# Units and scores over 64 of 128 contraction rows, and PV in two parts, in an attention layer with eight experts

**Profiler page.** One profiled execution on the slowest core, in us unless ns is written; L12 is line 12 of the kernel. 1 busy time (PEld: TensorE's weight loads), 2 busy tenths in 40 slices (PEclk: granted clock), 3 DMA queues, 4 the chain that ended last, 5 costly groups with the idle time before them and its releaser, 6 DMA issues.

```text
span 297.7 us, 5818 instructions; the slowest of 8 cores (291.8 to 297.7 us)
## 1 busy us (share of the span) xinstructions
PE 278.3 (93%) x2246; PEld 206.2 (69%) x2246; DVE 210.9 (71%) x474; ACT 190.4 (64%) x390; POOL 118.0 (40%) x128
## 2 busy tenths in 40 slices
PE   8969969999999999999999989999899879979994
PEld 3565848677777777776777767776556679857882
DVE  6468977888788878888879898888010257646675
ACT  1435316666666766775857775676698858957880
POOL 5469910826801841661390490230140160004321
PEclk9998987999999999999999999999999999998999
DMA  4176938103004203302400600200320000090001
GB/s 126 51 169 128 245 63 175 37 2 106 2 0 126 79 2 102 102 3 55 150 2 2 203 0 2 79 3 0 81 70 2 0 2 1 4 266 17 0 2 35
DMA packets 8694, 18.58 MB, mean 62 GB/s; under 512 B 1743, under 2 KB 4528, under 8 KB 8666
## 3 DMA queue, kind: packets, MB, share of 16 engines
q1 hardware_dynamic: 8666, 18.21, 23.9%
HBM read 11.07 MB, written 2.18 MB: 45 GB/s over the span
## 4 chain that ended last, share of the span: by engine, by line
PE 77%; DVE 9%; DMA 6%; ACT 4%; issue 2%; SPq 1%; POOL 0%; DVEq 0%; ACTq 0%; POOLq 0%
PE ps_a L486 19%; PE ps_y L521 16%; PE ps_s L452 12%; DVE max_x L958 4%; PE ps_m L452 2%; PE ps_m L676 2%; PE ps_a L609 2%; PE ps_a L613 2%; PE ps_a L610 2%; ACT probs L795 2%; DMA q<-gate_rows 2%; PE ps_a L494 2%; PE ps_s L642 2%; PE ps_s L639 2%; DMA q<-shift_t 2%
## 5 line engine op out<-in xcount | busy, mean ns | idle before, releaser
L958 DVE TENSOR_REDUCE max_x<-ps_a 128x1 f32<-128x400 f32 (+1 forms) x256 | 129.2, 567 | 25.3 <-PE ps_a L486 25.0
L795 ACT ACTIVATE probs<-ps_s 128x512 f32<-128x512 f32 (+1 forms) x209 | 105.6, 564 | 58.8 <-PE ps_s L452 42.1
L486 PE MATMUL ps_a<-kx,q 128*128 128x400 f32 (+1 forms) x256 | 98.0, 397 | 3.6 <-DMA kx<-k_parts 2.2
L486 PEld LDWEIGHTS ps_a<-kx,q 128*128 128x128 f32 x256 | 49.5, 194 | 29.5 <-DVE max_x L958 21.0
L452 PE MATMUL ps_s<-q,kx 128*128 128x256 f32 x310 | 63.3, 292 | 1.8 <-DMA q<-shift_t 1.8
L1263 POOL TENSOR_SCALAR q<-q_rows,head_mask 128x512 fp32r<-128x512 f32 (+1 forms) x32 | 46.9, 1484 | 38.7 <-DMA q_rows<-q_parts 38.7
L452 PEld LDWEIGHTS ps_s<-q,kx 128*128 128x128 f32 x310 | 55.2, 194 | 5.2 <-issue 2.7
L521 PE MATMUL ps_y<-probs,v 128*9 128x256 f32 (+1 forms) x832 | 55.4, 380 | 1.2 <-POOL probs L1274 0.8
L1274 POOL TENSOR_SCALAR_AFFINE_SELECT probs<-probs 128x512 f32<-128x512 f32 x16 | 10.2, 637 | 75.7 <-ACT probs L795 75.6
L521 PEld LDWEIGHTS ps_y<-probs,v 128*9 128x9 f32 (+1 forms) x832 | 17.2, 89 | 20.4 <-ACT probs L795 3.5
L1327 POOL TENSOR_TENSOR k_parts<-k_parts,v 128x512 f32<-128x512 f32 x6 | 10.0, 1660 | 37.9 <-DVE v L1038 37.9
(11 more groups left out here) (174 smaller groups left out, 411.9 us busy)
## 6 DMA issues: line engine op xcount, KB each, us to landing
ctx_in<-in_ffn_w SPq DMA_DIRECT2D x8, 512.0 KB, 4.3
kx<-k_rows SPq DMA_DIRECT2D x12, 232.1 KB, 3.6
kx<-k_parts SPq DMA_DIRECT2D x9, 232.1 KB, 4.8
k_rows<-probs SPq DMA_DIRECT2D x3, 512.0 KB, 6.9
q_rows<-q_parts SPq DMA_DIRECT2D x21, 64.0 KB, 2.6
q<-gate_rows SPq DMA_DIRECT2D x2, 512.0 KB, 6.7
probs<-gate_rows SPq DMA_DIRECT2D x2, 512.0 KB, 8.8
ctx_in<-in_ctx_t SPq DMA_DIRECT2D x2, 406.5 KB
```

Source lines behind the costliest of these rows:

```text
L486: mm = pe.matmul(out[:, 0:width], q_n[:, i, CROSS, qt * P:(qt + 1) * P], kx[:, g, k0:k0 + width], start=True, stop=True)
L795: act.activation(probs[:, s % 2, i, 0:n], score_banks[score_bank(number)][:, 0:n], ACT.Exp, scale=SCALE).then_inc(exp_done, 1)
L958: nc.vector.tensor_reduce(out, src, AX_X, ALU.max).then_inc(unit_reduced, 1)
```

**Starting point.**

| what | value |
|---|---|
| median of 3 runs | 299.31 us (298.68 to 299.62) |
| profiled execution | 299.45 us, span of its slowest core 297.7 us |
| spans of the eight cores | 291.8 to 297.7 us |
| PE (matmul) | 278.3 us busy, 93% |
| PEld (weight load) | 206.2 us, 69% |
| DVE (VectorE) | 210.9 us, 71% |
| ACT (ScalarE) | 190.4 us, 64% |
| POOL (GpSimd) | 118.0 us, 40% |
| chain that ended last | PE 77%, DVE 9%, DMA 6%, ACT 4% |

**Reference program.**

```python
# x [16, 256, 128], ctx [16, 1601, 64]; H = 16 heads of D = 8; E = 8 experts, top 2
def xattn(x, ctx):
    q, k, v = heads(x @ Wq + bq), heads(x @ Wk + bk), heads(x @ Wv + bv)
    att = where(causal, q @ k.T / sqrt(D), -inf)
    y = softmax(att) @ v
    qc, kc, vc = heads(x @ Wcq + bcq), heads(ctx @ Wck + bck), heads(ctx @ Wcv + bcv)
    y = y + softmax(qc @ kc.T / sqrt(D)) @ vc
    return join(y) @ Wp + bp
x = x + tanh(g_xattn) * xattn(layernorm(x), ctx)
x = x + tanh(g_ffn) * ffn(layernorm(x))       # router, then silu(x @ w1[e]) @ w2[e] of two experts
```

**Modification.** The units and scores of a head read only the 64 rows (0 to 63 or 64 to 127) in which the head's 32 rows lie, instead of all 128; the first group's units and the last group's scores keep 128. The heads are taken in the order 0, 2, 1, 3, so that one half follows the other: units alternate between the two heads of a pair, and the scores of a pair are issued matmul by matmul in turn. PV of a step, 16 matmuls, is split into two calls of eight, one for each 128 keys. The order in TensorE's stream becomes: unit, scores of two heads, unit, first PV, unit, scores of the other two, unit, second PV, and the fifth unit where there is one.

```diff
+HALF = P // 2
+HEAD_AT = (0, 2, 1, 3)
-    UNITS = [("cross", qt, i, kc) for i in range(GROUP) for qt in range(2) for kc in range(QUARTERS)]
+    UNITS = [("cross", qt, i, kc) for pair in (HEAD_AT[0:2], HEAD_AT[2:4]) for qt in range(2) for kc in range(QUARTERS) for i in pair]
+    def unit_rows(n, i):
+        return slice(0, P) if n == 0 else slice(i // 2 * HALF, (i // 2 + 1) * HALF)
+    def score_rows(n, i):
+        return slice(0, P) if n == NG - 1 else slice(i // 2 * HALF, (i // 2 + 1) * HALF)
...
-            def scores(s, k):
+            def scores(s, first):
+                g, pair = n % GROUPS, HEAD_AT[first:first + 2]
+                for k in (first, first + 1):
+                    score_bank_free(s, k)
...
+                q_k = [q[n % QSLOTS][score_rows(n, i), i, :, :] for i in pair]
+                k_k = [kx[score_rows(n, i), g, :] for i in pair]
                 if d < STEPS - 2:
                     for c in range(PAIR):
                         k0 = T + (PAIR * d + c) * P
-                        mm = pe.matmul(out[:, c * T:(c + 1) * T], kx[:, g, k0:k0 + P], q_i[:, CROSS, :], start=True, stop=True)
+                        for j in range(2):
+                            mm = pe.matmul(out[j][:, c * T:(c + 1) * T], k_k[j][:, k0:k0 + P], q_k[j][:, CROSS, :], start=True, stop=True)
+                            if c == PAIR - 1:
+                                mm.then_inc(scores_ready, 1)
...
-                    mm = pe.matmul(out[:, 0:width], q_n[:, i, CROSS, qt * P:(qt + 1) * P], kx[:, g, k0:k0 + width],
+                    mm = pe.matmul(out[:, 0:width], q_n[rows, i, CROSS, qt * P:(qt + 1) * P], kx[rows, g, k0:k0 + width],
...
-            def pv(s):
+            def pv(s, c):
...
-                if d < STEPS - 2:
+                if c == 0 and d < STEPS - 2:
                     pe.wait_ge(exp_done, GROUP * (s + 1))
...
-                for c in range(PAIR if d < STEPS - 1 else 1):
-                    t = PAIR * d + c
-                    for i in range(GROUP):
+                t = PAIR * d + c
+                for i in range(GROUP):
...
             for s in range(ALL):
-                for k in range(GROUP):
-                    if n < NG:
-                        for u in units[k:k + 1]:
-                            unit(n, u)
-                    if k == GROUP - 1 and d == 1 and done > 0:
-                        turn_y(done - 1)
-                    if s + 1 < ALL:
-                        scores(s + 1, k)
-                if n < NG:
-                    for u in units[GROUP:]:
-                        unit(n, u)
+                for u in units[0:1]:
+                    unit(n, u)
+                if s + 1 < ALL:
+                    scores(s + 1, 0)
+                for u in units[1:2]:
+                    unit(n, u)
+                pv(s, 0)
+                for u in units[2:3]:
+                    unit(n, u)
+                if d == 1 and done > 0:
+                    turn_y(done - 1)
+                if s + 1 < ALL:
+                    scores(s + 1, 2)
+                for u in units[3:4]:
+                    unit(n, u)
...
-                pv(s)
+                pv(s, 1)
+                for u in units[GROUP:]:
+                    unit(n, u)
...
-                number, i, d = GROUP * s + k, k, s % STEPS
+                number, i, d = GROUP * s + k, HEAD_AT[k], s % STEPS
```

More of the change, by code:

```diff
@@ L108, in parts_no @@
         return b * M + m if e == 1 else B * M + (e - HALVED) * M + m
-    UNITS = [("cross", qt, i, kc) for i in range(GROUP) for qt in range(2) for kc in range(QUARTERS)]
+    UNITS = [("cross", qt, i, kc) for pair in (HEAD_AT[0:2], HEAD_AT[2:4]) for qt in range(2) for kc in range(QUARTERS) for i in pair]
     UNITS += [("self", qt, i, 0) for qt in range(2) for i in (0, 2)]
     NU = len(UNITS)
-    HEAD_UNITS = 2 * QUARTERS
+    FIRST_UNIT_OF = {UNITS.index(("cross", 0, i, 0)): k for k, i in enumerate(HEAD_AT)}
+    def unit_rows(n, i):
+        return slice(0, P) if n == 0 else slice(i // 2 * HALF, (i // 2 + 1) * HALF)
+    def score_rows(n, i):
+        return slice(0, P) if n == NG - 1 else slice(i // 2 * HALF, (i // 2 + 1) * HALF)
     UNITS_AHEAD = [5, 3, 4, 5, 4, 5, 5, 5]
@@ L430, in after_read, with score_bank_free @@
                 read_by[bank] = (reader, count)
-            def scores(s, k):
-                n, d = divmod(s, STEPS)
-                g, i, number = n % GROUPS, k, GROUP * s + k
+            def score_bank_free(s, k):
+                number = GROUP * s + k
                 if number < BANKS:
@@ L443, in scores @@
                     pe.wait_ge(exp_done, bank_before(number) + 1)
-                if d == 0 and k == 0:
+            def scores(s, first):
+                n, d = divmod(s, STEPS)
+                g, pair = n % GROUPS, HEAD_AT[first:first + 2]
+                for k in (first, first + 1):
+                    score_bank_free(s, k)
+                if d == 0 and first == 0:
                     if n < GROUPS:
@@ L447, in scores @@
                     pe.wait_ge(shift_in, (n + 1) * DMA)
-                out, q_i = score_banks[score_bank(number)], q[n % QSLOTS][:, i, :, :]
+                out = [score_banks[score_bank(GROUP * s + k)] for k in (first, first + 1)]
+                q_k = [q[n % QSLOTS][score_rows(n, i), i, :, :] for i in pair]
+                k_k = [kx[score_rows(n, i), g, :] for i in pair]
                 if d < STEPS - 2:
@@ L455, in scores @@
                     if own == 0:
[L456 to L459, removed]
+                        for j in range(2):
+                            pe.matmul(out[j][:, 0:T], k_k[j][:, KW - P:KW], q_k[j][:, CROSS, :], start=True, stop=True)
+                    for j in range(2):
+                        pe.matmul(out[j][:, at:at + T - own * P], k_k[j][:, own * P:(own + 1) * P], q_k[j][:, SELF, own * P:T],
+                                  start=True, stop=True).then_inc(scores_ready, 1)
             def unit(n, u):
@@ L467, in unit @@
                         pe.wait_ge(kx_in[0], 3 * DMA)
-                    if u % HEAD_UNITS == 0 and u < GROUP * HEAD_UNITS:
-                        pe.wait_ge(first_spread, u // HEAD_UNITS + 1)
+                    if u in FIRST_UNIT_OF:
+                        pe.wait_ge(first_spread, FIRST_UNIT_OF[u] + 1)
                     if u == NU - GROUP:
@@ L481, in unit @@
                 kind, qt, i, kc = UNITS[u]
-                out, q_n = ps_a[:, number % BANKS, :], q[n % QSLOTS]
+                rows, out, q_n = unit_rows(n, i), ps_a[:, number % BANKS, :], q[n % QSLOTS]
                 if kind == "cross":
                     width, k0 = (QW, T + kc * QW) if kc < QUARTERS - 1 else (LAST_W, KEYS - LAST_W)
-                    mm = pe.matmul(out[:, 0:width], q_n[:, i, CROSS, qt * P:(qt + 1) * P], kx[:, g, k0:k0 + width],
+                    mm = pe.matmul(out[:, 0:width], q_n[rows, i, CROSS, qt * P:(qt + 1) * P], kx[rows, g, k0:k0 + width],
                                    start=True, stop=True)
@@ L493, in unit @@
                     for h in range(2):
-                        mm = pe.matmul(both[:, h, 0:(qt + 1) * P], q_n[:, i + h, SELF, own], kx[:, g, 0:(qt + 1) * P],
+                        mm = pe.matmul(both[:, h, 0:(qt + 1) * P], q_n[rows, i + h, SELF, own], kx[rows, g, 0:(qt + 1) * P],
                                        start=False, stop=(h == 1), skip_group_check=True)
                 mm.then_inc(unit_ready, 1)
-            def pv(s):
+            def pv(s, c):
                 n, d = divmod(s, STEPS)
                 b, g = divmod(n, GROUPS)
-                if d == 0:
+                if d == 0 and c == 0:
                     if n > 0:
@@ L510, in pv @@
                         pe.wait_ge(v_done, 1)
-                if d < STEPS - 2:
+                if c == 0 and d < STEPS - 2:
                     pe.wait_ge(exp_done, GROUP * (s + 1))
-                else:
+                elif c == 0:
                     pe.wait_ge(probs_masked, 2 * n + d - (STEPS - 2) + 1)
-                for c in range(PAIR if d < STEPS - 1 else 1):
-                    t = PAIR * d + c
-                    for i in range(GROUP):
[L518 to L527, removed]
+                if c == 1 and d == STEPS - 1:
+                    return
+                t = PAIR * d + c
+                for i in range(GROUP):
+                    p_i, v_i, y_i = probs[:, s % 2, i, :], v[b][:, t, GROUP * g + i, :], ps_y[32 * i:32 * i + VW, :, :]
+                    if t < NCH:
+                        keys = P if t < NCH - 1 else TAIL
+                        mm = pe.matmul(y_i[:, CROSS, :], v_i[0:keys, :], p_i[0:keys, c * T:(c + 1) * T],
+                                       start=(t == 0), stop=(t == NCH - 1))
+                    elif t == NCH:
+                        mm = pe.matmul(y_i[:, SELF, :], v_i, p_i[:, T:2 * T], start=True, stop=False)
+                    else:
+                        mm = pe.matmul(y_i[:, SELF, P:T], v_i, p_i[:, 0:P], start=False, stop=True)
```

(21 more changed lines are left out.)

**Effect.** Change in run time: +8.0%.

The changed kernel takes 322.78 us (median of 4 runs, 322.17 to 324.47) against 299.0 us for the kernel before in the same rounds: a ratio of 1.0803, 95% interval 1.0762 to 1.0844. It is 24 us slower.

A forecast was written before the change was run, and what follows sets the result against it. TensorE was taken to end each step between about 60 and 210 us; minus 0.45 us for scores, plus 0.2 to 0.3 for PV's split, over 48 steps saves 7 to 12 us: 290 us predicted, 280 to 302.

The forecast's parts named there:

- the saving of the side by side halves: Score matmuls on different row halves run side by side: four pairs cost about 0.45 us, not 0.9, a step.
- the split of PV: The exit after PV's last weights, 0.43 us, is paid twice a step, partly covered: estimated plus 0.2 to 0.3 us.
- one step was taken for all: The net saving per step was applied to 48 steps between 66 and 210 us: 7 to 12 us.
- The net of a middle step: Score saving against PV's second exit, between about 60 and 210 us: minus 0.15 to 0.25 us a step.
- the clock was taken as fixed: The prediction has no term for a change of TensorE's clock anywhere in the kernel.
- the end was taken as unchanged: The first units and the end after 210 us were taken as unchanged.
- The way to the other side that was named: Halves don't overlap or row changes empty the array; PV's second exit remains, 0.2 us in 64 steps: 312 us; slower 0.22.

**Why the prediction was wrong.**

**The main cause.** The new order of TensorE's stream is what makes the kernel slower: with all 128 rows kept, and TensorE's clock as high as before (0.975 to 0.989 on the eight cores), the order alone took the kernel from 299.0 to 324.0 us. Counted the other way, the 64 rows alone, in the old order, took it to 304.0 us, and the order on top of them to 322.8: the order is the larger part both ways. Undone piece by piece with 128 rows, its 25 us are four parts: 7 us for the first PV of each group, which waits for ScalarE's copy of the sums; 6 us for PV in two pieces in the other steps; 5 us for the fifth unit behind PV; and 7 us for scores in pairs, most of it in the two steps of a group in which a pair needs a bank that ScalarE is still to read. (The parts are the differences along one way of undoing them; by another way they would be somewhat different.) The 64 rows then give back 2.5 us a group while the clock is full (26.9 to 24.4 us), but on the slowest core the clock takes it away again: 322.8 us with 64 rows, 324.0 with 128.

**Where the 24 us stand.** With 64 rows and the new order the loss shows itself mostly as clock. On cores at full clock the second to fourth groups took 0.8 us more each than before, the fifth 1.4, the seventh 1.5 and the last 2.5: some 8 us (the sixth was at full clock on no core). The rest of the 24 us, some 15 by this estimate, the slowest core lost in spells at 1.2 GHz; its fifth to seventh groups took 29.4, 32.6 and 28.6 us, against 24.3, 25.5 and 22.3 before.

**What was right.** The prediction put the saving of the side by side halves at 0.45 us a step and the split of PV at 0.2 to 0.3. In the steps in the middle of a group both hold. With the new order and 128 rows, the fourth to sixth steps of a group took 3.38, 3.35 and 3.51 us, after 3.13, 3.02 and 3.25 before: 0.25 to 0.33 more. That is the split, since with PV in one piece they took 3.05, 3.03 and 3.21. With 64 rows they took 2.90, 2.63 and 3.08, which is 0.43 to 0.72 less than with 128 and 0.17 to 0.39 less than before. The saving is not all in the scores, to which the prediction gave the 0.45 us: four score matmuls took 0.34 us in alternating halves (median; 0.23 at best) and 0.47 over all rows, so two such fours save 0.26 to 0.48 us a step, and the units the rest. The Trainium skill's page "TensorEngine Tiling (Array Packing)", section "Key Properties", says that tiles of the array work independently. By that, the trace agrees: four score matmuls took 0.23 us behind two units in alternating halves, and 0.48 us over all rows.

**Step that failed: one step was taken for all.** The net of a middle step, minus 0.15 to 0.25 us, was multiplied by 48 steps. The steps around a group's border went the other way: the seventh and eighth took 0.8 us more together (6.2 instead of 5.4), the first to third 0.8 us more (9.6 instead of 8.8). So a group at full clock took 24.4 instead of 23.6 us, where 22 was forecast. The largest piece is one wait. PV adds into sums that ScalarE must have copied for the group before, and the old place of PV, at the end of the step, hid that copy: ScalarE held PV's weights up by 0.2 us. In the new place TensorE stood for 1.27 us at a group's first PV. When the first PV of each group alone was moved back behind the units, the changed kernel fell from 322.8 to 310.2 us, more than half of what it had lost. The forecast counted what PV costs and did not follow what PV waits for.

**Step that failed: the clock was taken as fixed.** With the same order, 128 rows ran at 0.975 to 0.989 of the full clock and 64 rows at 0.897 to 0.957. In one profiled execution of the change the core with clock 0.897 took 321.6 us and a core with 0.957 took 308.5, so the lower clock cost the slowest core some 13 us more than the fastest. The spells begin behind gaps of TensorE. First the wait for the sums at the start of the fourth group, on core 2 of the change, with the windows around it (us; PE, PEld, DVE, ACT, POOL; PEclk, DMA share, GB/s):

```profile
122.48 0.62 PE L542 MATMUL ps_y<-probs,v 128*9 128x256 f32 x8 [1.27 <-ACT xn L831]
...
122.00:124.00 2.00, 1.51 (x20) 0.71 (x22) 0.63 (x2) 1.18 (x3) 1.06 (x1) 0.94 0.74 234
124.00:126.00 2.00, 2.00 (x19) 1.07 (x15) 1.25 (x4) 1.03 (x3) 2.00 (x2) 0.50 0.13 49
```

The same wait with the new order and 128 rows, core 2, at the start of the third group:

```profile
101.01 0.62 PE L542 MATMUL ps_y<-probs,v 128*9 128x256 f32 x8 [1.02 <-ACT xn L831]
...
100.00:102.00 2.00, 0.99 (x11) 0.56 (x12) 0.73 (x2) 1.45 (x3) 1.54 (x1) 1.00 0.79 254
102.00:104.00 2.00, 2.00 (x20) 1.37 (x19) 1.53 (x3) 1.09 (x2) 2.00 (x3) 1.00 0.00 0
```

And the stretch of core 0 of the change ahead of its longest spell, in the sixth group, where TensorE waits for VectorE:

```profile
184.00:186.00 2.00, 2.00 (x27) 1.24 (x29) 1.58 (x4) 1.66 (x4) 1.92 (x3) 1.00 0.00 0
186.00:188.00 2.00, 1.15 (x13) 0.51 (x12) 2.00 (x4) 1.79 (x4) 1.63 (x2) 1.00 0.00 0
188.00:190.00 2.00, 1.75 (x13) 0.74 (x15) 1.64 (x4) 0.65 (x2) 0.00 (x0) 0.81 0.00 0
...
188.25 0.44 PE L506 MATMUL ps_a<-kx,q 64*128 64x400 f32 x1 [1.11 <-DVE max_x L988]
```

In the second to seventh groups of the eight cores the change has 48 such waits for the sums, and in 17 places the clock falls at the end of one or up to 1.4 us behind it; five more falls, the longest spells among them, stand behind a gap of 1.1 to 1.8 us in the sixth group, and the last three behind one of 0.6 us at the end of the seventh. With 128 rows in the same order there are 48 waits for the sums too, of 1.0 us each, and the clock falls behind none. So waits alone don't explain it. 64 rows alone don't either: in the old order, where the group's start has no such wait, they ran at 0.960 to 0.982. (Three of the few falls there have no gap of TensorE ahead of them, so a gap is not the only way to one.) The Trainium skill's page "TensorE: Matmul & The Clock Gate", section "HAM oscillation — how this bites in real kernels", describes falls of the clock in a kernel whose TensorE idles while it waits for DMA. Here gaps of TensorE stand ahead of the falls too, but with 128 rows the same wait at a group's start cost no clock. Why, whether for fewer rows at work, less time at work because they run side by side, or a wait that is up to 0.3 us longer than with 128 rows, no run tells apart.

**Step that failed: the end was taken as unchanged.** The last group, whose scores keep 128 rows, took 22.0 instead of 19.5 us at full clock. With PV in one piece it took 19.6: the split costs there as well, and nothing is saved.

**The way to the other side that was named** (the halves don't overlap, or every change of rows empties the array, 312 us) had the sign but not the mechanism. The halves overlap. A change between 128 and 64 rows does cost something: behind the mask, a matmul over 128 rows, the next one came 0.22 us later where it had been 0.04, and 64 rows in the old order took 304.0 us, with a group 0.4 us longer. The Trainium skill's page "TensorEngine Tiling (Array Packing)", section "Key Properties", also says that a change of the tiling mode drains the engine, and the later start behind the mask fits that.

**The two sides don't add.** With 128 rows PV in one piece is better than in two (310.8 against 324.0 us, and 316.8 without the wait); with 64 rows PV in one piece (316.8) is worse than two parts without the wait (310.2), since the units then come in a bunch and TensorE waits 1.7 us a group for VectorE. None of the variants comes down to 299.0 us.

**To carry to other kernels.**

When a piece of work moves earlier in an engine's stream, list every wait it carries and look up in the trace when each is satisfied at the new place, for the border steps one by one: one PV part in eight steps was worth about 13 of 24 us. A matmul that gets shorter is not yet a gain where the next engine still has to free its bank: with 64 rows and PV in one piece TensorE stood 1.7 us a group for VectorE. And read the granted clock of every core, not of one: here the half rows saved 9 us on core 2, the fastest, against the same order with 128 rows (308.5 after 317.8 us), and nothing on the slowest core (321.6 after 321.8).

**What the runs showed of the hardware.**

Matmuls over rows 0 to 63 and 64 to 127 that write different banks ran side by side in 32-bit types: 0.23 us for four with 256 columns at best and 0.34 in the median, 0.47 us over all rows. The granted clock of eight cores that ran one program ranged from 0.897 to 0.957, and by and large the longer span went with the lower clock, while with 128 rows in the same order it was 0.975 to 0.989. Behind waits of TensorE of 1.2 to 1.3 us the clock fell to 1.2 GHz in 17 of 48 cases with 64 rows, behind waits of 1.0 us with 128 rows in none of 48. A matmul over 64 rows started 0.22 us behind one over 128, where one over 128 started 0.04 us behind it.
